# Merging the node-table stage and the target-row stage of a two-layer graph network into one software pipeline

## What was changed

The preparation now transposes the keys and sources first, so that their indices are there early; the histogram of all 50 groups is then made at one go, while the source rows of the first 33 groups are gathered to DRAM. The node pairs no longer run beside the histogram. After the node table there is one loop of 54 steps: each handles a group of target rows (table gathers, selection, sums, carry from the tile before, W, tanh, residual) and zero, one or two new node pairs, by the list `started`; one batch of statistics in each step serves the edges, the first and the second normalization of nodes. The source rows of the last 17 groups are gathered directly in this loop. A run of one target that crosses tiles is carried forward in the order of tiles, on VectorE, from one tile's last column to the next; its finished row stands in its last tile only, and the second layer is given it through `run_end` and `last_rows` in `turned_d`, which moves the emptying of that transpose from ScalarE to VectorE. The core of the diff:

```diff
+        started = {-1: [0, 1]}
+        due, k_ = 0, 2
+        for s_ in range(NS):
+            rate = 0 if s_ >= G - 1 else 45 if s_ < GH else 100
+            due += rate
+            n_ = min(due // 64, PAIRS - k_)
+            due -= 64 * (due // 64)
+            started[s_] = list(range(k_, k_ + n_))
+            k_ += n_
+        assert k_ == PAIRS and max(len(a) for a in started.values()) <= 2
+
+        def pairs_of(s, back):
+            return started.get(s - back, [])
+
+        def batch_of(s):
+            e = s - E0 - 3
+            return 0 <= e < G, pairs_of(s, 1), pairs_of(s, 3)
...
+            mark["src"] = prep.used
+            nc.vector.tensor_scalar(hi_i[:, :], ckey, 0.5 - P / 2, 1.0 / P, ALU.add, ALU.mult)
+            link(nc.vector.tensor_scalar(valid[:, :], ckey, NO_KEY, None, ALU.is_lt))
+            nc.vector.tensor_tensor(idx_dst[:, :], ckey, valid[:, :], ALU.mult)
+            link(nc.vector.tensor_copy(hi_f[:, :], hi_i[:, :]))
+            link(nc.vector.scalar_tensor_tensor(lo_f[:, :], hi_f[:, :], -float(P), ckey, ALU.mult, ALU.add))
+            mark["idx"] = prep.used
+
+            def hot(g):
+                u = g % 2
+                if g >= 2:
+                    v.wait_ge(s_hot_used, g - 1)
+                for t in range(GT):
...
+            for g in range(6, G):
+                hot(g)
...
+            def second_sum(k):
+                v.wait_ge(sN["h"], 2 * (k + 1))
+                nc.vector.tensor_tensor(nh[k % NH], nx[k % NX], nh[k % NH], ALU.add).then_inc(sN["z2"], 1)
...
+            def carry_b(g, t):
+                at = g * GT + t
+                if t == 0:
+                    v.wait_ge(sB["A"], g + 1)
+                    v.wait_ge(sB_first[g % NKEY], 16 * (g // NKEY + 1))
+                    if g >= NAT:
+                        v.wait_ge(sB["O"], g - NAT + 1)
+                if at == 0:
+                    before_it = 0.0
+                else:
+                    v.wait_ge(sB["Aev"], at)
+                    column = ((t - 1) % GT) * P + K - 1
+                    before_it = baT[:, (at - 1) // GT % NAT, column:column + 1]
+                nc.vector.scalar_tensor_tensor(baT[:, g % NAT, t * P:(t + 1) * P], bfirst[:, g % NKEY, t * P:(t + 1) * P], before_it,
+                                               bank[4 + 2 * (g % 2)][:, t * P:(t + 1) * P], ALU.mult, ALU.add).then_inc(sB["Aev"], 1)
...
+            def norm_batch_b(s, beside):
+                edges, firsts, seconds = batch_of(s)
+                lo = 0 if edges else FIRST if firsts else SECOND
+                hi = SECOND + PT * len(seconds) if seconds else FIRST + PT * len(firsts) if firsts else GT
+                b, q = batch_no[s], batch_no[s] % 3
+                rstd, st, tmp = rstd_b[q][:, lo:hi], st_b[:, lo:hi, :], tmp_b
+                v.wait_ge(s_stat, stats_done[0])
+                nc.vector.tensor_tensor(tmp[:, 0, lo:hi], st[:, :, 1], st[:, :, 4], ALU.add)
...
+                inv_sqrt(chain, rstd, var_b[:, lo:hi], mhalf_b[:, lo:hi], tmp[:, 0, lo:hi], beside, 4)
+                if edges:
+                    g = s - E0 - 3
+                    chain.link(nc.vector.tensor_tensor(rstd_b[q][:, 0:GT], rstd_b[q][:, 0:GT], settled[:, g * GT:(g + 1) * GT],
+                                                       ALU.mult), beside, 14)
+                else:
+                    beside(14)
+                nc.vector.scalar_tensor_tensor(shift_b[q][:, lo:hi], mean_b[:, lo:hi], -1.0, rstd, ALU.mult, ALU.mult).then_inc(s_norm, 1)
+
+            def step_b(s):
+                g = s - E0
+                now, late = pairs_of(s, 0), pairs_of(s, 2)
+
+                def beside(i):
+                    if i == 0 and late:
+                        second_sum(late[0])
+                    if 1 <= i <= GT and 0 <= g - 1 < G:
+                        carry_b(g - 1, i - 1)
+                    if i == 5 and 0 <= g - 2 < G:
+                        residual_b(g - 2)
+                    if i == 6 and now:
+                        first_sum(now[0])
+                    if 7 <= i < 7 + PT and late:
+                        second_stat(late[0], 0, i - 7)
+
+                if s in batch_no:
+                    norm_batch_b(s, beside)
+                else:
+                    for i in range(15):
+                        beside(i)
+                if 0 <= g - 2 < G:
+                    statistics_b(g - 2)
+                for a, k in enumerate(now):
+                    if a:
+                        first_sum(k)
+                    for t in range(PT):
+                        first_stat(k, a, t)
+                for k in late[1:]:
+                    second_sum(k)
+                    for t in range(PT):
+                        second_stat(k, 1, t)
+                if 0 <= g < G:
+                    edge_weights(g)
+                    select_b(g)
+
+            for s in range(NS):
+                step_b(s)
...
+            v.wait_ge(s_ends_pe, 1)
+            link(nc.vector.tensor_copy(row_first[:, :], bank[6][:, 0:T]))
+            link(nc.vector.tensor_tensor_scan(run_end[:, 0:T - 1][:, ::-1], chain_a[:, 0:T - 1][:, ::-1],
+                                              row_first[:, 1:T][:, ::-1], 0.0, ALU.mult, ALU.add))
...
+            def turned_d(g):
+                v.wait_ge(sC["T"], g + 1)
+                v.wait_ge(sD_last[g % CKEY], 16 * (g // CKEY + 1))
+                if g >= NDT:
+                    v.wait_ge(sD["O"], g - NDT + 1)
+                for t in range(GT):
+                    at = g * GT + t
+                    ins = nc.vector.scalar_tensor_tensor(cdT[:, g % NDT, t * P:(t + 1) * P], dlast[:, g % CKEY, t * P:(t + 1) * P],
+                                                         run_end[:, at:at + 1], bank[1][:, t * P:(t + 1) * P], ALU.mult, ALU.add)
+                ins.then_inc(sC["dT"], 1)
...
+            def hidden(k, w):
+                if w == 0 and k >= NH:
+                    act.wait_ge(sN_outst[k % NH], 32 * (k // NH))
+                act.wait_ge(sN["O"], 2 * k + w + 1)
+                nc.scalar.activation(nh[k % NH][:, w * GT:(w + 1) * GT, :].rearrange("p t d -> p (t d)"), bank[2 + w][:, :],
+                                     ACT.Silu).then_inc(sN["h"], 1)
...
+            for s in range(NS):
+                g = s - E0
+                edges, firsts, seconds = batch_of(s)
+                if 0 <= g - 1 < G:
+                    tanh_b(g - 1)
+                if s in batch_no:
+                    act.wait_ge(s_norm, batch_no[s] + 1)
+                    q = batch_no[s] % 3
+                for a, k in enumerate(firsts):
+                    first_norm(k, a, q)
+                if edges:
+                    edge_norm(g - 3, q)
+                for k in firsts:
                     for w in range(2):
...
+                        keep_turned(k, w)
+                for a, k in enumerate(seconds):
+                    second_norm(k, a, q)
+                for k in firsts:
+                    for w in range(2):
+                        hidden(k, w)
...
+            for s in range(NS):
+                g = s - E0
+                if 0 <= g - 1 < G:
+                    out_b(g - 1)
+                for k in pairs_of(s, 1):
+                    for w in range(2):
+                        turn_nodes(k, w)
+                for k in pairs_of(s, 1):
+                    for w in range(2):
+                        out_nodes(k, w)
+                if 0 <= g < G:
+                    sums_b(g)
...
+            pool.wait_ge(s_chain, mark["src"])
+
+            for g in range(GH):
+                u = g % NXS
+                if g >= NXS:
+                    pool.wait_ge(sH_st[u], 16 * (g // NXS))
+                for t in range(GT):
+                    gather(bxs[:, u, t, :], x[:, :], idx_src, g, t, sH_xs[u])
+
+            pool.wait_ge(s_chain, mark["idx"])
+            pool.wait_ge(s_tab, 32)
+
+            for g in range(G):
+                u = g % NTAB
+                if g >= NTAB:
+                    pool.wait_ge(sB["w"], g - NTAB + 1)
+                for t in range(GT):
+                    gather(tabs[:, u, t, :], node_tab[:, :], idx_src, g, t, sB_tab[u])
+                if g >= GH:
+                    u = g % NXS
+                    pool.wait_ge(sB["A"], g - NXS + 1)
                     for t in range(GT):
...
+                        gather(bxs[:, u, t, :], x[:, :], idx_src, g, t, sB_xg[u])
+                u = g % NXD
+                if g >= NXD:
+                    pool.wait_ge(sB_st[u], 16 * (g // NXD))
                 for t in range(GT):
                     gather(bxd[:, u, t, :], x[:, :], idx_dst, g, t, sB_xd[u])
```

More of the change, by code:

```diff
@@ L38, in gnn_kernel @@
     PAIRS = NG // 2
[L39 removed]
+    assert NG % 2 == 0 and (N - (NG - 1) * NODE_GROUP) % GT == 0
     HI = -(-N // P)
@@ L155, in view @@
                 return v_.rearrange("p (t d) -> p t d", d=D)
+            if shape[0] == "flat":
+                return v_
```

(337 more changed lines are left out.)

664 lines of the change are left out of this document (218 added, 446 removed).

## The computation

```python
deg = jnp.maximum(jax.ops.segment_sum(jnp.ones(dst.shape, jnp.float32), dst, num_segments=50000), 1.0)
deg_isqrt = deg ** (-0.5)
x = _layernorm(x + _L0_gnn_ref(x, deg_isqrt[:, None], W, b, src, dst), axis=-1)
# _L0: msg = x[src] * norm[src]; agg = segment_sum(msg, dst) * norm; tanh(agg @ W.T + b)
x = _layernorm(x + _L1_gnn_ref(x, edge_index, edge_attr_64, w1, b1, w2, b2, wg, bg, wu, bu), axis=-1)
# _L1: m = [h[src], h[dst], e]; msg = (silu(m @ w1 + b1) @ w2 + b2) * sigmoid(m @ wg + bg)
#      agg = segment_sum(msg, dst) / max(deg, 1); silu([h, agg] @ wu + bu)
```

## Where the time went without the edit

| what | value |
|---|---|
| median of 3 runs | 1473.6 us (1472.86 to 1474.72) |
| profiled execution, its time / its span | 1472.41 us / 1470.7 us |
| busy: PE, VectorE (DVE), ScalarE (ACT), GpSimd (POOL) | 1030.8, 1086.5, 712.3, 1019.1 us |
| moved by DMA | 240.66 MB, mean 164 GB/s |

### One profiled run, no edit

One profiled execution on the slowest core, in us unless ns is written; L12 is line 12 of the kernel. 1 busy time (PEld: TensorE's weight loads), 2 busy tenths in 40 slices (PEclk: granted clock), 3 DMA queues, 4 the chain that ended last, 5 costly groups with the idle time before them and its releaser, 6 DMA issues. The chain is left out here.

```text
span 1470.7 us, 26698 instructions
## 1 busy us (share of the span) xinstructions
PE 1030.8 (70%) x6419; PEld 853.1 (58%) x6419; DVE 1086.5 (74%) x4664; ACT 712.3 (48%) x1631; POOL 1019.1 (69%) x1011
## 2 busy tenths in 40 slices
PE   1366566654776767655636332999999999999991
PEld 1244445443665656555635331787878787878780
DVE  5999999998888888549787782457566666666662
ACT  0276777774776776522312211345444444444442
POOL 0777777751777777777777774557777777777735
PEclk9987877786667777567767765999999999999996
DMA  2467777773665565468867645344545444444411
GB/s 63 120 216 232 239 229 227 235 230 112 206 207 183 191 202 184 141 201 256 225 191 205 189 123 152 96 135 121 144 122 144 127 139 131 137 132 134 133 59 31
DMA packets 257843, 240.66 MB, mean 164 GB/s; under 512 B 57427, under 2 KB 188336, under 8 KB 257759
## 3 DMA queue, kind: packets, MB, share of 16 engines
q1 hardware_dynamic: 225759, 189.97, 41.4%
q0 software_dynamic: 32000, 49.69, 13.0%
HBM read 151.22 MB, written 91.33 MB: 165 GB/s over the span
## 5 line engine op out<-in xcount | busy, mean ns | idle before, releaser
L1343 POOL DMA_INDIRECT room<-in_x_dram,idx_src x200 | 214.5, 1073 | 100.4 <-issue 57.0
L1343 POOL DMA_INDIRECT tabs<-node_tab,idx_src x200 | 209.2, 1046 | 101.0 <-issue 60.7
L902 PE MATMUL bank<-ident,room 128*128 128x128 f32 x792 | 151.2, 337 | 182.0 <-ACT room L772 134.5
L1400 POOL DMA_INDIRECT out_dram<-room,idx_out x200 | 203.1, 1015 | 90.8 <-issue 62.3
L1343 POOL DMA_INDIRECT room<-x_tab,idx_x x200 | 195.1, 975 | 92.1 <-issue 64.8
L1343 POOL DMA_INDIRECT room<-in_x_dram,idx_dst x200 | 194.7, 973 | 61.7 <-issue 57.6
L902 PEld LDWEIGHTS bank<-ident,room 128*128 128x128 f32 x792 | 109.0, 170 | 211.6 <-issue 148.9
L772 ACT ACTIVATE room<-room,shift_n,rstd_n 128x128 f32<-128x128 f32 x392 | 156.1, 480 | 149.3 <-DVE shift_n L488 147.3
L698 DVE SCALAR_TENSOR_TENSOR room<-room,bank 128x128 f32<-128x128 f32 x200 | 69.5, 348 | 173.1 <-PE bank L1087 152.5
L951 PEld LDWEIGHTS bank<-wux,room 128*128 128x128 f32 x784 | 164.3, 290 | 12.3
L951 PE MATMUL bank<-wux,room 128*128 128x128 f32 x784 | 157.7, 369 | 0.0
(11 more groups left out here) (237 smaller groups left out, 2683.3 us busy)
## 6 DMA issues: line engine op xcount, KB each, us to landing
x_tab<-room SPq DMA_DIRECT2D x147, 256.0 KB, 3.0
room<-src_feat SPq DMA_DIRECT2D x100, 256.0 KB, 3.8
room<-key_rows SPq DMA_DIRECT2D x100, 256.0 KB, 4.1
room<-in_x_dram SPq DMA_DIRECT2D x97, 256.0 KB, 3.9
out_dram<-room SPq DMA_DIRECT2D x97, 256.0 KB
src_feat<-room SPq DMA_DIRECT2D x50, 256.0 KB, 3.3
room<-x_tab SPq DMA_DIRECT2D x50, 256.0 KB, 3.0
room<-first_rows SPq DMA_DIRECT2D x50, 256.0 KB, 4.5
```

Source lines behind the costliest of these rows:

```text
L902: return nc.tensor.transpose(dest, src_, ident[0:parts, 0:parts])
L1343: nc.gpsimd.indirect_dma_start(dest, None, table, bass.IndirectOffsetOnAxis(ap=idx[:, at:at + 1], axis=0)).then_inc(s_done, 16)
L1400: nc.gpsimd.indirect_dma_start(out[:, :], bass.IndirectOffsetOnAxis(ap=idx_out[:, at:at + 1], axis=0), dout[:, g % NOUT, t, :], None, boun ...
```

## On the chip

New time over old: 1.1225, so slower.

| what | before | after |
|---|---|---|
| median | 1474.16 us (1472.86 to 1477.59) | 1655.28 us (1653.62 to 1657.44) |
| ratio, 95% interval | | 1.1225 [1.1201, 1.125] |
| span of the profiled execution | 1470.7 us | 1655.6 us |
| first gather of source rows | 36.28 us | 10.67 us |
| first gather from the node table | | 185.33 us |

The change makes the kernel 12% slower. The whole loss, 185.7 us, lies ahead of the second layer, which takes as long as before. So the stretch to look at is the merged loop.

A forecast was written before the change was run, and what follows sets the result against it. It took turns between ScalarE and VectorE to bound the merged loop: start 205 us plus 880 us ends near 1085; with some 15 us between stages and 575 us for the TensorE-bound second layer, 1675 us, range 1530 to 1750.

The forecast's parts named there:

- Slower, at 1675 us: Whole kernel: predicted to end at 1675 us, range 1530 to 1750, with chance 0.79 for slower.
- The start of the loop: Merged loop begins after 132 gathers of 1.36 us, 180 us behind a start put at 25 us: at 205 us.
- ScalarE's turn with one node pair: Merged loop: two scalings 3.2 each, two emptied banks 1.1, silu 1.1, edge rows 1.6, together 10.2 us.
- VectorE's turn: Merged loop: second sum 1.2, carry 4 x 0.35, statistics 8 x 0.2, other operations 3.6; 7.8 us, about 40 times.
- A step without a second sum: Merged loop: some 14 such steps, priced at 5 us each, 70 us in the loop's sum.
- the sum for the loop: Merged loop: ScalarE's node pairs 420, edge groups 80, VectorE's turns 312, steps without second sum 70: 880 us, ending near 1085.
- The second layer at 575 us: Second layer: bound by TensorE, 527 of 560 us; turned_d adds 70 us to VectorE, which has room.
- the named wait: Merged loop: VectorE's second sum at a step's head waits for silu, ScalarE's last work, so the two engines take turns.
- The way to the other side: Merged loop: turns overlap, loop follows the gathers at 640 to 660 us, time about 1430 us; chance of faster 0.19.

## Afterwards

### Why the prediction was right, and where it was thin

The main cause of the 181 us: in the merged loop two engines take turns instead of working side by side, because each step's first operations on VectorE need what ScalarE and TensorE do last in the step before. VectorE waited 289.4 us for silu in 40 steps. With a pair's second sum moved one step later and the edge sums moved ahead of the output matmuls of the nodes, and no other change, the kernel took 1431.4 us instead of 1655.3, so the order within the loop costs 224 us. Without it the merged design would be 3% faster than the kernel before (0.9686 [0.9657, 0.9714]), not 12% slower.

- Slower, at 1675 us: right, 1655.3 us was measured. What decided it was a dependence read from the diff (a pair's second sum one step after its first normalization, where the kernel before left two pairs between them), priced by rows of the kernel before.
- The start of the loop, 205 us by 132 gathers of 1.36 us behind an assumed 25 us: the first gather from the node table came at 185.3 us. The gathers were there from 10.7 us on, and 132 of them and their gaps took 172 us, 1.30 each.
- ScalarE's turn with one node pair, 10.2 us: 9.7 us in one step of the timeline (400.04 to 409.76). VectorE's turn from the second sum to the end of the batch of statistics, 7.8 us: 6.0 us in that step, and 7.2 us in the step behind it, which had a first sum as well (426.19 to 433.38). The terms are right in kind; that of VectorE is up to 30% high.
- A step without a second sum was priced at 5 us for VectorE, 1.6 for the edge rows and 3.2 for a second scaling where it has one, 9.8 us in all. One such step, from batch end to batch end, took 11.4 us (433.38 to 444.76), and by another way: VectorE's own list filled 9.8 us, it waited 1.6 us for the edge sums, and ScalarE's work ran beside it. No turns are taken there.
- That the sum for the loop came so near, 880 us against 894 (185.3 to 1079.4), is in part luck. ScalarE was busy for 506 of 895 us, priced at 500, and idle for 389, priced at 382 as VectorE's turns. But silu waited 62 us for the output matmuls of the nodes, within ScalarE's own turn, where the sum had no wait; that leaves some 327 us for VectorE's turns. A price too high and a wait left out made up for each other.
- The second layer at 575 us, bound by TensorE with room for VectorE's added work: right in kind, 562 us, with 527 us of TensorE as before.
- What the prediction missed: it named one wait, that of the second sum for silu, and there was a second of nearly equal length, that of the carry (which hands a run's sum from tile to tile) for the edge sums, which TensorE did behind the output matmuls of the nodes. The sum holds all the same, since the two waits run side by side. A repair by the named wait alone would have failed: with only the second sum moved one step later the kernel still took 1605.2 us, and VectorE's wait for the edge sums rose from 41 to 256 us.
- The way to the other side, about 1430 us if the turns overlapped and the loop followed the gathers at 640 to 660 us: this is near what the kernel with both moves did, 1431.4 us with a loop of 671.

### What to carry to other kernels

When a loop is pipelined over several engines with lists in order, ask of each engine's first wait in a step which operation it needs, and where that stands in its engine's list: if it is the last one of the step before, the engines take turns, and the step costs the sum of their turns and not the longest. A table of waits credits a stretch of idle time only to the wait that ended last; before repairing it, look in the timeline for a second one that ends almost with it. Here the edge sums ended 0.25 us after silu in one step of the timeline, and moving the second sum or the edge sums alone gained little (50 and 6 us), both together 224 us. A loop in which no engine is full is a sign to look for such turns: here the busiest engine worked 62% of it.

### What the runs showed of the hardware

Where TensorE waited more, its granted clock was lower. The same 2,072 matmuls of the loop were busy for 452 us with a mean granted clock of 0.61 in the loop of 895 us, and for 379 us at 0.71 in the reordered loop of 671 us; in the second layer, where TensorE is busy for 527 of 563 us, the clock was 0.97. Such a mean is one over stretches at either level, 1.2 or 2.4 GHz. The Trainium skill, page "TensorE: Matmul & The Clock Gate", section "Part 1: The HAM clock gate", says that the array is throttled by default and that its activity releases the throttle; the trace agrees, with 0.61 against 0.97. TensorE was busy for little more than half of either loop, so its work alone sets the length of neither. What the lower clock added to the turns, in which silu waited 62 us for the output matmuls of the nodes, no run separates.
